# A clear behind every indirect transfer, and two pairs' scatters dealt out between the sends of the expert blocks

## The chip, the cores and the metric

The kernel runs on one core of one Trainium2 chip. What counts is the device time of one execution in microseconds (us). Three runs of the kernel before took 1144.95, 1146.06 and 1147.72 us; the median is 1146.06.

## What is computed

The input is 4096 tokens of width 128 (16 sequences of 256). They first go through an encoder of eight layers, behind a layer norm and with a residual around it: linear attention with 16 heads, then a feed-forward part of width 512, each followed by a layer norm. A mixture of experts follows, again behind a layer norm and with a residual:

```python
xn = layernorm(x) * gamma + beta
probs = softmax((xn @ router_w.T) / 1.5)      # 8 experts
w, idx = top_k(probs, 2)                      # each token goes to 2 experts
y_e = silu(xn @ W1[e]) @ W2[e]                # 128 -> 512 -> 128
out = sum over the 2 experts of w * y_e, + x
```

The change touches only the mixture of experts and the last work of the encoder that runs beside it.

## The kernel before, in words

The tokens are cut into eight units `u` of 512 (four tiles `t` of 128 each), and two units make a pair `p` (0 to 3). The pairs form two groups, (0, 1) and (2, 3). The experts are not computed for every token. Each normalized token row is written twice, once for each of its two experts, to a place in a DRAM array `xs` that is sorted by expert; this is done by **scatters**, indirect transfers from GpSimd (POOL) with one row for each of 128 tokens (L790). Eight of them belong to a unit (two experts `k`, four tiles), so there are 64. The sorted array is then worked off in **blocks** of 128 rows that have one expert each. There are 78 blocks: 0 to 8 need pair 0, 9 to 38 pairs 0 and 1, 39 to 47 pairs up to 2, and 48 to 77 all four.

For a block `b` the engines do the following, each in its own loop over the blocks, in program order:

- SyncE (SP) loads the weights `w1` of the block's expert (`load_weights`, L442) and the rows (`load_block`, L456) into a ring of 8 buffers. Ahead of the first block of a pair it waits until all scatters up to this pair have landed (`sent`), and it runs ahead of the block only as far as the ring allows.
- TensorE (PE) transposes the rows (`flip_block`, L1815) two blocks ahead, multiplies by W1 (`block_up`, L1825) one block ahead, and by W2 (`block_down`, L1842).
- ScalarE (ACT) writes the transposed rows with gamma and beta (`block_features`, L1025) and does the silu (L1019).
- VectorE (DVE) scales the result by the token's weight (`block_result`, L1480 and L1481) into one of 22 buffers (`YB`). For block 22 and up it first waits until the buffer's earlier contents have been sent.
- POOL sends the 128 result rows with an indirect transfer to the tokens' places in a DRAM array `ys` (`send_block`, L797).

At the end SP loads `ys`, VectorE adds it to the residual (`add_results`), and SP stores the output.

Between the blocks the engines prepare the later pairs. Which block's turn a step is put behind is written out by hand in each engine's loop: statistics of the outer residual (`stack_moments`, `sum_moments` on VectorE; `stack_inv` L704 and L705, `sum_inv` L711 to L714 on POOL), `outer_residual` on VectorE (L1254, L1259), transposes of the token features on TensorE (`flips`), the router (`logits`, `routing`, `slots`, `weights`, `table` on VectorE, `rank` on TensorE, `exponentials` on ScalarE), and the rows to scatter (`token_rows` on ScalarE, L996). The last unit pair of the last encoder layer also still needs its second layer norm: `inv_std2(LAST, 3, h)` on POOL (L602 to L607), then `norm2(LAST, 3, h)` on ScalarE (L899), then `last_residual` on VectorE. An engine carries out its list strictly in order, so a step that waits holds up everything behind it on that engine.

On POOL the order is: 32 scatters of pairs 0 and 1, with `sum_inv(1)` behind the eighth and `stack_inv(4)`, `stack_inv(5)` behind the 24th; `inv_std2(LAST, 3, 0)`, `sum_inv(2)`, `inv_std2(LAST, 3, 1)`; then the sends, with 16 scatters of pair 2 in one piece before send 8, `stack_inv` of units 6 and 7 before send 14, `sum_inv(3)` before send 22, 16 scatters of pair 3 before send 33, and `keep_inv` (L777 to L780) before sends 50, 53, 56 and 59. A scatter waits for `slot_done` (VectorE's `weights` of its pair) and `xrow_done` (ScalarE's `token_rows` of its unit).

`link(ins)` stands behind a POOL instruction whose result the next one needs: it adds one to a semaphore at the instruction's end, and POOL waits for that value before it goes on.

Of the kernel before, what the change touches and what calls it, by code (L numbers as in the profile page):

```python
# [27 lines left out]
P = 128  # L28
# [5 lines left out]
T = 4  # L34
# [29 lines left out]
FILLS = LAYERS - 2  # L64
# [42 lines left out]
def build(nc, x, rows, cols, wqkv, wo, w1, w2, router, out):  # L107
    ctx = ExitStack()
    with ctx:
# [382 lines left out]
        def _(pool):  # L492
# [119 lines left out]
            def inv_std2(l, s, h):  # L612
                inv_std(2 + h, mv2_done, var2_done, pow2_done, rstd2_done, upto(l, s, h, base=8),
                        x2_done, upto(l, s - 1, h, base=8))
# [93 lines left out]
            def sum_inv(p):  # L708

                pool.wait_ge(mvg_done, 2 * p + 2)  # L710
                g.tensor_scalar(g_neg[p][:, :], f_mv[1][p][:, :, 0], -1.0, 0.0, ALU.mult, ALU.add)  # L711
                link(g.tensor_scalar(n_var[p][:, :], f_mv[1][p][:, :, 1], 1.0 + EPS, EPS * EPS, ALU.mult, ALU.add))
                link(g.tensor_tensor(n_std[p][:, :], n_var[p][:, :], half8[:, :], ALU.pow))
                g.tensor_tensor(n_shift[p][:, :], n_std[p][:, :], g_neg[p][:, :], ALU.mult).then_inc(std_done, 1)  # L714
# [60 lines left out]
            def keep_inv(p):  # L775
# [3 lines left out]
                g.tensor_tensor(g_shift[p][:, :], g_std[p][:, :], g_neg[p][:, :], ALU.mult)  # L779
                g.tensor_scalar(g_one[p][:, :], g_std[p][:, :], 1.0, 1.0, ALU.mult, ALU.add).then_inc(fin_ready, 1)  # L780

            def scatter(u, k):

                if u == 0 and k == 0:
                    pool.wait_ge(filled, 16 * FILLS)
                pool.wait_ge(slot_done, u // 2 + 1)
                pool.wait_ge(xrow_done, u + 1)
                for t in range(T):
                    at = (u % 2) * T + t
                    g.indirect_dma_start(  # L790
                        out=xs, out_offset=bass.IndirectOffsetOnAxis(ap=slot_i[u // 2][:, k, at:at + 1], axis=0),
                        in_=xrow[u % XROW][:, k, t, :], in_offset=None).then_inc(sent[u % XROW], 16)

            def send_block(b):

                pool.wait_ge(y_done, b + 1)
                g.indirect_dma_start(  # L797
                    out=ys, out_offset=bass.IndirectOffsetOnAxis(ap=y_row[:, b % YB:b % YB + 1], axis=0),
                    in_=y_slot(b % YB), in_offset=None,
                    bounds_check=2 * TOKENS - 1, oob_is_err=False).then_inc(y_sent[b % YB], 16)  # L800

            inv_std1(LAST, 3, 0)
            inv_std1(LAST, 3, 1)
# [15 lines left out]
            scatter(3, 0)  # L819
            scatter(3, 1)  # L820
            inv_std2(LAST, 3, 0)
            sum_inv(2)
            inv_std2(LAST, 3, 1)
            for b in range(N_BLOCKS):
                if b == 8:
                    for u in (4, 5):
                        scatter(u, 0)
                        scatter(u, 1)
                elif b == 14:
                    stack_inv(6)  # L830
                    stack_inv(7)
                elif b == 22:
                    sum_inv(3)
                elif b == 33:
                    for u in (6, 7):
                        scatter(u, 0)
                        scatter(u, 1)
                elif b in (50, 53, 56, 59):
                    keep_inv((b - 50) // 3)
                send_block(b)  # L840

        @block.scalar
        def _(act):
# [68 lines left out]
            def norm2(l, s, h):  # L913
                wait(act, rstd2_done, upto(l, s, h, base=8))
                scale_rows(2 + h, s2[h], s2[h], x2_done)
# [129 lines left out]
            block_features(1)  # L1045
            for b in range(N_BLOCKS):
                silu(b)
                if b in (11, 12):
                    norm2(LAST, 3, b - 11)
                if b + 2 < N_BLOCKS:  # L1050
                    block_features(b + 2)
                if b == 5:
                    feature_rows(4)
                    feature_rows(5)
                elif b == 8:
                    token_rows(4)
                elif b == 9:
                    exponentials(2)
                elif b == 10:
                    token_rows(5)  # L1060
                elif b == 29:
                    feature_rows(6)
                    feature_rows(7)
                elif b == 31:
                    token_rows(6)
                elif b == 32:
                    token_rows(7)
                elif b == 34:
                    exponentials(3)
                elif b in range(61, 61 + 2 * HALVES, 2):  # L1070
                    keep_sum((b - 61) // 2)
# [3 lines left out]
        def _(dve):  # L1075
# [188 lines left out]
            def sum_moments(u):  # L1264

                dve.wait_ge(outer_done, u + 1)
                half_moments(1, u, x_all, mvg_done)
# [79 lines left out]
            def last_residual(u):  # L1347

                dve.wait_ge(x2_done, upto(LAST, u // 2, u % 2, base=8))
                for kind, op in ((R_GIN, ALU.mult), (R_BIN, ALU.add)):  # L1350
                    r = row[:, LAYERS % 2, kind:kind + 1, :].to_broadcast([P, T, P])
                    ins = d.tensor_tensor(res_a[:, u], s2[u % 2][:, :, :] if kind == R_GIN else res_a[:, u], r, op)
                    if kind == R_GIN:
                        link(ins)
                ins.then_inc(z_done, 1)
                dve.wait_ge(z_done, u - T + 1)
# [4 lines left out]
            def logits(p):  # L1361

                k = p % 2
                dve.wait_ge(std_done, p + 1)
                if p == 0:
                    dve.wait_ge(rb_done, 1)
                link(d.tensor_tensor(offset[k][:, :, :], over_experts(n_shift[p][:, :]),
                                     r_bias[:, 1:2, :].to_broadcast([P, 2 * T, EXPERTS]), ALU.mult))
                link(d.tensor_tensor(offset[k][:, :, :], offset[k][:, :, :],
                                     r_bias[:, 0:1, :].to_broadcast([P, 2 * T, EXPERTS]), ALU.add))  # L1370
                dve.wait_ge(r_mm, p + 1)
                link(d.tensor_tensor(raw[:, :, :], ps(1)[:, 0:2 * T * EXPERTS].rearrange("p (t e) -> p t e", t=2 * T),
                                     over_experts(n_std[p][:, :]), ALU.mult))
                link(d.tensor_tensor(raw[:, :, :], raw[:, :, :], offset[k][:, :, :], ALU.add))
                link(d.tensor_reduce(mx[:, :], raw[:, :, :], AX.X, ALU.max))
                link(d.tensor_tensor(rel[:, :, 0:EXPERTS], raw[:, :, :], over_experts(mx[:, :]), ALU.subtract))
# [143 lines left out]
            for b in range(N_BLOCKS):  # L1520
                block_result(b)
                if b in (1, 2):
                    outer_residual(b + 3)
                elif b in (3, 4):
                    sum_moments(b + 1)
                elif b == 7:
                    logits(2)
                elif b == 8:
                    routing(2)
                elif b == 10:  # L1530
                    slots(2)
                    weights(2)
                elif b == 11:
                    table(2)
                elif b in (13, 14):
                    last_residual(b - 7)
                elif b in (15, 16):
                    stack_moments(b - 9)
                elif b in (22, 23):
                    outer_residual(b - 16)  # L1540
                elif b in (24, 25):
                    sum_moments(b - 18)
                elif b == 31:
                    logits(3)
                elif b == 32:
                    routing(3)
                elif b == 34:
                    slots(3)
                    weights(3)
                elif b == 35:  # L1550
                    table(3)
                elif b >= N_BLOCKS - 3:
                    add_results(b - N_BLOCKS + 3)
# [5 lines left out]
        def _(pe):  # L1559
# [300 lines left out]
            flip_block(1)  # L1860
            block_up(0)
            for b in range(N_BLOCKS):
                if b in (4, 28):
                    u = 4 if b == 4 else 6
                    flips(u)
                    flips(u + 1)
                if b + 2 < N_BLOCKS:
                    flip_block(b + 2)
                if b + 1 < N_BLOCKS:
                    block_up(b + 1)  # L1870
                if b in (10, 34):
                    rank((10, 34).index(b) + 2)
                block_down(b)
                if b in (5, 29):
                    router_product(2 if b == 5 else 3)

# [39 lines left out]
```

## Time and profile before

| | us |
|---|---|
| median of three runs | 1146.06 |
| the profiled execution | 1148.57 |
| its span in the trace | 1146.8 |
| TensorE busy | 1022.3 (89%) |
| ScalarE busy | 841.4 (73%) |
| POOL busy | 796.8 (69%) |
| VectorE busy | 795.8 (69%) |
| first scatter starts | 908.8 |
| last send starts | 1129.7 |

Busy time is what the engine's own rows add up to; a DMA that an engine only issues is not in it, except for POOL's indirect transfers, whose rows (`DMA_INDIRECT`) last as long as POOL works on them. The transfer itself comes after that row. The encoder takes the first 900 us or so; everything that the change touches lies behind.

### The profile page before, as it was taken

The numbers are of one execution on the slowest core, as the hardware profiler recorded it, in microseconds if no ns is written. First come the engines' busy times: TensorE is split into PE (matmuls) and PEld (weight loads), VectorE is DVE, ScalarE is ACT, GpSimd is POOL, SyncE is SP. The second block draws the span as 40 slices with busy tenths as digits, with TensorE's granted clock in tenths as the row PEclk, the third lists the DMA queues.
The fourth block names the chain that finished last, engine by engine and source line by source line (L and its number), as shares of the span: only waits on it lengthen the run. The fifth ranks groups of instructions, "written<-read, shape, count | busy, mean of one in ns | idle before, by whom it ended". The sixth has DMA issues, their size and how long they took to land.

```text
span 1146.8 us, 26779 instructions
## 1 busy us (share of the span) xinstructions
PE 1022.3 (89%) x7766; PEld 958.1 (84%) x7766; DVE 795.8 (69%) x2770; ACT 841.4 (73%) x1621; POOL 796.8 (69%) x1207
## 2 busy tenths in 40 slices
PE   5799999999988999999799999999999838987993
PEld 4698898999887989989698988899998728987983
DVE  6867677788766877877577777777789965453114
ACT  6777788788777878888688888878886736654572
POOL 5958777667665766676467666766767777776772
PEclk9999999999998999999999999999999859989997
DMA  4100010070025002500520052006000345654685
GB/s 130 47 1 15 28 39 2 15 161 10 2 65 113 11 1 60 117 10 15 98 67 11 15 94 78 2 15 126 29 2 1 89 136 167 200 153 140 200 249 162
DMA packets 85180, 82.50 MB, mean 72 GB/s; under 512 B 6779, under 2 KB 65791, under 8 KB 85024
## 3 DMA queue, kind: packets, MB, share of 16 engines
q1 hardware_dynamic: 80480, 72.18, 24.5%
q0 software_dynamic: 4544, 8.47, 2.1%
q8 instruction: 70, 1.15, 0.4%
q14 instruction: 86, 0.70, 0.2%
HBM read 45.15 MB, written 29.44 MB: 65 GB/s over the span
## 4 chain that ended last, share of the span: by engine, by line
PE 41%; DVE 24%; issue 14%; POOL 9%; ACT 6%; DMA 3%; SPq 3%; DVEq 0%; POOLq 0%; ACTq 0%
PE ps L1676 10%; PE ps L1610 6%; DVE stat L1082 5%; PE ps L1616 4%; PE ps L1642 4%; PE ps L1842 3%; PE ps L1825 3%; PE ps L1564 3%; ACT s L899 3%; PE ps L1566 3%; PE ps L1565 3%; DVE kt L1115 3%; DVE x_lo L1163 2%; DVE kv L1126 2%; DVE mv L1086 2%
## 5 line engine op out<-in xcount | busy, mean ns | idle before, releaser
L899 ACT ACTIVATE s<-s,shift,rstd 128x128 f32<-128x128 f32 x512 | 210.3, 482 | 62.3 <-POOL shift L607 62.2
L1676 PE MATMUL ps<-this_w,hid 128*128 128x128 f32 x2048 | 249.0, 278 | 1.9 <-issue 1.9
L1676 PEld LDWEIGHTS ps<-this_w,hid 128*128 128x128 f32 x2048 | 240.5, 195 | 2.5 <-issue 2.5
L882 ACT ACTIVATE hid<-ps,col 128x512 f32<-128x512 f32 x256 | 157.0, 684 | 9.7 <-PE ps L1566 9.3
L605 POOL TENSOR_TENSOR rstd<-var,neg_half 128x4 f32<-128x4 f32 x136 | 144.0, 1059 | 20.9 <-POOL var L603 17.6
L644 POOL TENSOR_TENSOR res_a<-s,row 128x512 f32<-128x512 f32 x60 | 76.8, 1279 | 78.4 <-ACT s L899 78.4
L1564 PE MATMUL ps<-x_hi,this_w 128*128 128x512 f32 x256 | 110.6, 432 | 4.2 <-DVE x_lo L1163 4.2
L1082 DVE BATCH_NORM_STATS2 stat<-s 128x6 f32<-128x128 f32 x512 | 110.2, 277 | 0.3 <-issue 0.3
L602 POOL TENSOR_SCALAR shift<-mv 128x4 f32<-128x4 f32 x136 | 28.6, 210 | 117.5 <-DVE mv L1086 114.3
L1566 PE MATMUL ps<-x_hi,this_w 128*128 128x512 f32 x256 | 102.2, 399 | 0.0
L1565 PE MATMUL ps<-x_lo,this_w 128*128 128x512 f32 x256 | 102.0, 399 | 0.0
L632 POOL TENSOR_TENSOR res_f<-res_f,row 128x512 f32<-128x512 f32 x64 | 92.2, 1441 | 10.7 <-POOL res_f L630 9.4
L1842 PE MATMUL ps<-heads,hid 128*128 x624 | 87.2, 284 | 8.8 <-DVE kt L1481 4.8
L1616 PE MATMUL ps<-ident,s 128*128 128x128 f32 x480 | 74.5, 278 | 22.8 <-ACT s L899 22.8
L1610 PE MATMUL ps<-kv,heads 128*128 128x144 f32 x512 | 72.4, 295 | 18.5 <-DVE x_lo L1163 15.3
L1842 PEld LDWEIGHTS ps<-heads,hid 128*128 128x128 f32 x624 | 78.9, 198 | 10.8 <-issue 10.4
L1480 DVE COPY y_row<-xblk 128x1 int32<-128x1 int32 x78 | 11.9, 153 | 109.0 <-PE ps L1842 107.3
L630 POOL TENSOR_TENSOR res_f<-s,row 128x512 f32<-128x512 f32 x64 | 82.6, 1290 | 5.9 <-DVE s L1175 3.6
L1610 PEld LDWEIGHTS ps<-kv,heads 128*128 128x128 f32 x512 | 66.0, 193 | 23.7 <-issue 20.1
L1175 DVE TENSOR_TENSOR s<-ps,res_f 128x512 f32<-128x512 f32 x64 | 43.9, 687 | 59.6 <-PE ps L1676 59.6
L1616 PEld LDWEIGHTS ps<-ident,s 128*128 128x128 f32 x480 | 56.2, 142 | 30.0 <-ACT s L899 25.1
L790 POOL DMA_INDIRECT xs<-xrow,slot_i x64 | 63.1, 986 | 25.7 <-issue 18.2
(217 smaller groups left out, 2762.3 us busy)
## 6 DMA issues: line engine op xcount, KB each, us to landing
xs<-pad SPq DMA_DIRECT2D x6, 2925.0 KB, 17.2
res_a<-w SPq DMA_DIRECT2D x39, 256.0 KB
xblk<-xs SPq DMA_DIRECT2D x78, 65.0 KB
raw_w<-w SPq DMA_DIRECT2D x18, 256.0 KB, 7.2
row<-rows SPq DMA_DIRECT2D x9, 512.0 KB, 5.0
this_w<-next_w SPq DMA_DIRECT2D x8, 512.0 KB, 3.5
this_qkv<-next_qkv SPq DMA_DIRECT2D x7, 384.0 KB, 2.6
scaled_w<-w SPq DMA_DIRECT2D x10, 256.0 KB
```

The lines of the kernel that those rows point to most:

```text
L605: g.tensor_tensor(rstd[i][:, :], var[i][:, :], neg_half[:, :], ALU.pow).then_inc(pow_sem, 1)
L632: g.tensor_tensor(res_f[h][:, :, :], res_f[h][:, :, :], rows_of(R_B1, lw), ALU.add).then_inc(resf_done, 1)
L882: a.activation(hid[h][:, c, :], ps(3 + h + c), ACT.Gelu, bias=col[:, bass.ds(lw * FF + (C_C1 + c), 1)]).then_inc(hid_done, 1)
L899: ins = a.activation(dst[:, t, :], src[:, t, :], ACT.Identity, bias=shift[i][:, t:t + 1], scale=rstd[i][:, t:t + 1])
L1082: ins = d.bn_stats(stat[i][:, t, :], src[:, t, :])
L1564: t_.matmul(out_, a_hi, b_hi, start=True, stop=False)
L1565: t_.matmul(out_, a_hi, b_lo, start=False, stop=False)
L1566: return t_.matmul(out_, a_lo, b_hi, start=False, stop=True)
L1610: ins = t_.matmul(bank[h][:, t // 2, (t % 2) * KVW:(t % 2 + 1) * KVW], qt[h][:, t * P:(t + 1) * P], kv[h][:, t // 2, :], start=True, stop= ...
L1616: ins = t_.transpose(ps(b)[:, t * P:(t + 1) * P], src[:, t, :], ident[:, :])
L1676: ins = t_.matmul(ps(3 if h == 0 else 6)[:, t * P:(t + 1) * P], hid[h][:, c, t * P:(t + 1) * P], this_w2[:, c, :], start=c == 0, stop=c == ...
L1842: ins = t_.matmul(ps(6 + b % 2)[:, 0:P], hid[b % 2][:, 0, c * P:(c + 1) * P], w2_all[:, bass.ds(expert, 1), c, :], start=c == 0, stop=c == ...
```

## The change

Two things are done. A function `pause` clears a 128x128 part of a buffer that is no longer used (`scaled_qkv`), under `link`; it stands behind every scatter and every send. And the scatters of pairs 2 and 3 are no longer issued in two pieces of 16: one scatter follows each of the sends 7 to 22 (pair 2) and 24 to 39 (pair 3). With it several steps move to earlier blocks: on POOL `inv_std2(LAST, 3, 1)` before `sum_inv(2)`, `stack_inv` of units 6 and 7 from 14 to 5, `sum_inv(3)` from 22 to 13; on ScalarE `norm2` of the last pair from 11 and 12 to 2 and 3 and pair 3's rows from 29 to 34 to 19 to 23; on VectorE and TensorE the steps that go with them.

```diff
--- before.py
+++ after.py
@@ -779,17 +779,31 @@
                 g.tensor_tensor(g_shift[p][:, :], g_std[p][:, :], g_neg[p][:, :], ALU.mult)
                 g.tensor_scalar(g_one[p][:, :], g_std[p][:, :], 1.0, 1.0, ALU.mult, ALU.add).then_inc(fin_ready, 1)
 
+            def pause():
+
+                link(g.memset(scaled_qkv[:, 0:P], 0.0))
+
+            def scatter_tile(u, k, t):
+
+                if t == 0:
+                    if u == 0 and k == 0:
+                        pool.wait_ge(filled, 16 * FILLS)
+                    pool.wait_ge(slot_done, u // 2 + 1)
+                    pool.wait_ge(xrow_done, u + 1)
+                at = (u % 2) * T + t
+                g.indirect_dma_start(
+                    out=xs, out_offset=bass.IndirectOffsetOnAxis(ap=slot_i[u // 2][:, k, at:at + 1], axis=0),
+                    in_=xrow[u % XROW][:, k, t, :], in_offset=None).then_inc(sent[u % XROW], 16)
+                pause()
+
             def scatter(u, k):
 
-                if u == 0 and k == 0:
-                    pool.wait_ge(filled, 16 * FILLS)
-                pool.wait_ge(slot_done, u // 2 + 1)
-                pool.wait_ge(xrow_done, u + 1)
                 for t in range(T):
-                    at = (u % 2) * T + t
-                    g.indirect_dma_start(
-                        out=xs, out_offset=bass.IndirectOffsetOnAxis(ap=slot_i[u // 2][:, k, at:at + 1], axis=0),
-                        in_=xrow[u % XROW][:, k, t, :], in_offset=None).then_inc(sent[u % XROW], 16)
+                    scatter_tile(u, k, t)
+
+            def scatter_part(p, i):
+
+                scatter_tile(2 * p + i // (2 * T), i // T % 2, i % T)
 
             def send_block(b):
 
@@ -798,6 +812,7 @@
                     out=ys, out_offset=bass.IndirectOffsetOnAxis(ap=y_row[:, b % YB:b % YB + 1], axis=0),
                     in_=y_slot(b % YB), in_offset=None,
                     bounds_check=2 * TOKENS - 1, oob_is_err=False).then_inc(y_sent[b % YB], 16)
+                pause()
 
             inv_std1(LAST, 3, 0)
             inv_std1(LAST, 3, 1)
@@ -819,25 +834,21 @@
             scatter(3, 0)
             scatter(3, 1)
             inv_std2(LAST, 3, 0)
+            inv_std2(LAST, 3, 1)
             sum_inv(2)
-            inv_std2(LAST, 3, 1)
             for b in range(N_BLOCKS):
-                if b == 8:
-                    for u in (4, 5):
-                        scatter(u, 0)
-                        scatter(u, 1)
-                elif b == 14:
+                if b == 5:
                     stack_inv(6)
                     stack_inv(7)
-                elif b == 22:
+                elif b == 13:
                     sum_inv(3)
-                elif b == 33:
-                    for u in (6, 7):
-                        scatter(u, 0)
-                        scatter(u, 1)
                 elif b in (50, 53, 56, 59):
                     keep_inv((b - 50) // 3)
                 send_block(b)
+                if 7 <= b < 7 + 4 * T:
+                    scatter_part(2, b - 7)
+                elif 24 <= b < 24 + 4 * T:
+                    scatter_part(3, b - 24)
 
 
         @block.scalar
@@ -1045,8 +1056,8 @@
             block_features(1)
             for b in range(N_BLOCKS):
                 silu(b)
-                if b in (11, 12):
-                    norm2(LAST, 3, b - 11)
+                if b in (2, 3):
+                    norm2(LAST, 3, b - 2)
                 if b + 2 < N_BLOCKS:
                     block_features(b + 2)
                 if b == 5:
@@ -1058,14 +1069,14 @@
                     exponentials(2)
                 elif b == 10:
                     token_rows(5)
-                elif b == 29:
+                elif b == 19:
                     feature_rows(6)
                     feature_rows(7)
-                elif b == 31:
+                elif b == 20:
                     token_rows(6)
-                elif b == 32:
+                elif b == 21:
                     token_rows(7)
-                elif b == 34:
+                elif b == 23:
                     exponentials(3)
                 elif b in range(61, 61 + 2 * HALVES, 2):
                     keep_sum((b - 61) // 2)
@@ -1524,6 +1535,8 @@
                 elif b in (3, 4):
                     sum_moments(b + 1)
                 elif b == 7:
+                    stack_moments(6)
+                    stack_moments(7)
                     logits(2)
                 elif b == 8:
                     routing(2)
@@ -1532,22 +1545,20 @@
                     weights(2)
                 elif b == 11:
                     table(2)
+                elif b in (5, 6):
+                    last_residual(b + 1)
                 elif b in (13, 14):
-                    last_residual(b - 7)
+                    outer_residual(b - 7)
                 elif b in (15, 16):
-                    stack_moments(b - 9)
-                elif b in (22, 23):
-                    outer_residual(b - 16)
-                elif b in (24, 25):
-                    sum_moments(b - 18)
-                elif b == 31:
+                    sum_moments(b - 9)
+                elif b == 20:
                     logits(3)
-                elif b == 32:
+                elif b == 21:
                     routing(3)
-                elif b == 34:
+                elif b == 23:
                     slots(3)
                     weights(3)
-                elif b == 35:
+                elif b == 24:
                     table(3)
                 elif b >= N_BLOCKS - 3:
                     add_results(b - N_BLOCKS + 3)
@@ -1860,7 +1871,7 @@
             flip_block(1)
             block_up(0)
             for b in range(N_BLOCKS):
-                if b in (4, 28):
+                if b in (4, 18):
                     u = 4 if b == 4 else 6
                     flips(u)
                     flips(u + 1)
@@ -1868,10 +1879,10 @@
                     flip_block(b + 2)
                 if b + 1 < N_BLOCKS:
                     block_up(b + 1)
-                if b in (10, 34):
-                    rank((10, 34).index(b) + 2)
+                if b in (10, 23):
+                    rank((10, 23).index(b) + 2)
                 block_down(b)
-                if b in (5, 29):
+                if b in (5, 19):
                     router_product(2 if b == 5 else 3)
```

## Rows read from the trace of the kernel before

**Rows 1.** Busy time in one stretch: PE, PEld, DVE, ACT, POOL; granted clock, DMA share, GB/s.
```profile
1050.00:1100.00 50.00, 44.51 (x380) 43.83 (x379) 9.45 (x46) 26.09 (x53) 39.53 (x46) 0.97 0.63 188
```

**Rows 2.** Waits from 850 us on: engine, line <- releaser: us in total, times, longest.
```profile
DVE y_row L1480 <- PE ps L1842: 107.3, 64, 8.3
...
PE ps L1815 <- DMA xblk<-xs: 20.5, 8, 9.0
...
DVE res_a L1254 <- POOL f_std L705: 6.3, 1, 6.3
```

**Rows 3.** The chain that ended last: start us, us, what.
```profile
931.70 2.36 DMA xs<-xrow,slot_i
...
1056.24 2.52 DMA xs<-xrow,slot_i
1059.05 1.81 DMA xblk<-xs
...
1129.67 2.48 DMA ys<-hid,y_row
```

**Rows 4.** The two lines' instructions: duration ns min/median/max, first and last start.
```profile
L790 POOL DMA_INDIRECT xs<-xrow,slot_i x64: 954/958/1366, 908.8 to 1056.2; - x64
...
L797 POOL DMA_INDIRECT ys<-kt,y_row x32: 966/972/1090, 963.0 to 1121.5; - x32
```

**Rows 5.** Timeline of POOL, 954 to 964 us: start, us, what [idle before <-releaser].
```profile
954.85 0.95 POOL L790 DMA_INDIRECT xs<-xrow,slot_i  x1 [0.30 <-issue]
955.83 0.22 POOL L602 TENSOR_SCALAR shift<-mv 128x4 f32<-128x4 f32 x1
...
957.50 0.20 POOL L607 TENSOR_TENSOR shift<-shift,rstd 128x4 f32<-128x4 f32 x1
958.24 0.20 POOL L711 TENSOR_SCALAR g_neg<-f_mv 128x8 f32<-128x8 f32 x1 [0.54 <-DVE f_mv L1239]
...
963.05 1.09 POOL L797 DMA_INDIRECT ys<-kt,y_row  x1 [0.55 <-DVE kt L1481]
```

**Rows 6.** Timeline of POOL around a `keep_inv`, 1077 to 1083 us.
```profile
1077.95 0.98 POOL L797 DMA_INDIRECT ys<-kt,y_row  x1 [0.30 <-issue]
1079.00 0.19 POOL L777 TENSOR_SCALAR g_one<-f_mv 128x8 f32<-128x8 f32 x1
...
1081.76 1.09 POOL L797 DMA_INDIRECT ys<-kt,y_row  x1 [0.37 <-issue]
```

**Rows 7.** Timeline of POOL: a clear at the start, a scatter behind `sum_inv(1)`.
```profile
0.79 0.20 POOL L495 MEMSET ident<- 128x128 f32 x1 [0.29 <-POOLq L1910]
...
922.12 1.09 POOL L790 DMA_INDIRECT xs<-xrow,slot_i  x1 [0.51 <-issue]
```

**Rows 8.** Timeline: a scatter and a send with the VectorE instructions that release them.
```profile
974.81 0.16 DVE L1434 TENSOR_TENSOR xrow<-ex,total 128x4 f32<-128x4 f32 x1
975.25 0.96 POOL L790 DMA_INDIRECT xs<-xrow,slot_i  x1 [2.12 <-DVE xrow L1434]
...
1117.88 0.34 DVE L1481 TENSOR_SCALAR kt<-ps,xblk 128x128 f32<-128x128 f32 x1
...
1118.99 0.97 POOL L797 DMA_INDIRECT ys<-kt,y_row  x1 [1.41 <-DVE kt L1481]
```

**Rows 9.** Timeline of ScalarE: the silus of blocks 2, 4 and 7.
```profile
947.76 0.60 ACT L1019 ACTIVATE hid<-ps 128x512 f32<-128x512 f32 x1 [1.25 <-PE ps L1825]
...
951.59 0.60 ACT L1019 ACTIVATE hid<-ps 128x512 f32<-128x512 f32 x1 [0.43 <-PE ps L1825]
...
961.19 0.60 ACT L1019 ACTIVATE hid<-ps 128x512 f32<-128x512 f32 x1 [0.43 <-PE ps L1825]
```

**Rows 10.** Timeline of VectorE: one unit's `sum_moments`.
```profile
954.16 0.85 DVE L1236 BATCH_NORM_STATS2 f_stat<-x_all 128x6 f32<-128x128 f32 x4
955.04 0.38 DVE L1239 BATCH_NORM_AGGREGATE f_mv<-f_stat 128x2 f32<-128x6 f32 x4
```

**Rows 11.** The page's costliest groups: busy us, mean ns of one, idle before.
```profile
L605 POOL TENSOR_TENSOR rstd<-var,neg_half 128x4 f32<-128x4 f32 x136 | 144.0, 1059 | 20.9 <-POOL var L603 17.6
```

## The prediction

> **What bounds the kernel now.** I read the stretches first [rows 1]: between 1050 and 1100 us TensorE is busy 44.5 of 50 us and POOL (GpSimd) 39.5 of 50, so the second half of the block phase is paced by TensorE with POOL not far behind. The waits from 850 us on [rows 2] say what TensorE itself lacks: its block transposes (L1815) waited 20.5 us in 8 times for `xblk`, the rows that the scatters have put in place, and VectorE waited 107 us for TensorE. The chain of waits [rows 3] names who is behind those 8 waits: twice it goes from a POOL scatter (L790) through its landing to the load of a block, for block 0 (scatter at 931.70) and for block 48 (scatter at 1056.24, load at 1059.05); it ends with POOL's last send at 1129.67 and 17.1 us of loading, adding and storing to the end of the span, 1146.8. The groups of the two lines [rows 4] give the size of POOL's queue: 64 scatters and 78 sends, 142 indirect transfers of some 0.96 us each, with about 0.30 us of "issue" between them. 142 x 1.27 = 180 us of the 221 us from the first scatter (908.8, [rows 4]) to the last send. POOL has about 40 us to spare over the whole tail, of which its other work takes some 25. Anything that adds more than about 0.1 us to each transfer makes POOL the bound.
>
> **The clear, step by step.** After an indirect transfer POOL's next instruction starts 0.03 to 0.07 us later (954.85 + 0.95 to 955.83 in [rows 5]; 1077.95 + 0.98 to 1079.00 in [rows 6]). A clear of 128x128 took 0.20 us [rows 7]. Through `link` the sequencer then waits for it, and only then lets the next transfer go. How long a transfer takes to start once its semaphore comes is in [rows 8]: the scatter at 975.25 began 0.28 us after the VectorE write that released it had ended (974.81 + 0.16 = 974.97); the send at 1118.99 began 0.77 us after its own (1117.88 + 0.34 = 1118.22). 
> So a scatter's period goes from 1.26 to 0.96 + 0.07 + 0.20 + 0.28 = 1.51 us, a send's from 1.27 to 0.97 + 0.07 + 0.20 + 0.77 = 2.01 us, and a dealt pair (send, clear, scatter, clear) takes 3.52 us. Bounds: nothing at all, if the clear fits into the 0.30 us of "issue" that are there anyway; 2.0 us for both kinds, if the scatter too pays 0.77. I take 1.51 and 2.01, since each has a row of its own kind. A gain from the clear by itself has no row that speaks for it: the first transfer behind a POOL instruction took 1.09 us, not less (922.12 in [rows 7]).
>
> *The Trainium skill, "Perfetto Trace Analysis", section on the DMA instruction by SWDGE, has an instruction decoded and pushed into the wait queue before its semaphores are satisfied, so that decoding lies under the wait. The scatter's 0.28 us agrees; the send's 0.77 us does not. By that rule alone a send too would cost 0.28 us after the clear; this is the first rival below.*
>
> **The 32 scatters of the first two pairs.** They run from 908.84 to 954.85 with other work twice between them. Each gap grows by 0.25, each of the three ends by 0.27. The 16th, on which block 0 hangs, moves from 931.70 by 3.8 us; block 0 and what follows move with it. The 32nd moves by 7.7 us to 962.6.
>
> **The moved normalization.** `norm2(LAST, 3, h)` goes on ScalarE from blocks 11 and 12 to 2 and 3. It waits for `inv_std2(LAST, 3, h)`, which POOL does only behind the 32 scatters: 955.83 to 957.70 before [rows 5], now 963.8 to 965.7, the second one 967.6. ScalarE reaches it after the silu of block 2, at 947.76 [rows 9] + 3.8 + 0.6 = 952.2, and stands in order there; the silus of blocks 3 and up are queued behind. Two normalizations of 1.64 us, and the silu of block 4 comes at about 970.5 instead of 951.59, 19 us late. That is a new stall of TensorE (15 of the 19 us are new even beside the clears' 3.8). Next, `sum_inv(2)` stands before send 0 and waits for VectorE's sums of block 4's turn: the result about 2.4 us after the silu (0.60 of silu, a TensorE product of 1.06 and the hops, an estimate), 972.9, statistics of 0.85 and their aggregation [rows 10] to 974.5, and 2.5 us of `sum_inv` (958.24 to 960.70, [rows 5], four instructions). Send 0 starts at 977.5 instead of 963.05 [rows 5].
>
> **POOL from send 0 on.** It has nothing to wait for but itself, with one exception:
> sends 0 to 4, 5 x 2.01: 987.6. `stack_inv(6)`, (7), two additions of 0.20 and two powers of 1.06 ([rows 11], the same form) with hops: 2.7, to 990.3; their input (VectorE at block 7, silu 979 + 2.9 + 2.4) is there by 984.5. Sends 5 and 6: send 7 starts at 994.8. The first dealt scatter needs `slot_done` for pair 2: 974.97 [rows 8], which was 13.8 us after the silu of block 7 (961.19, [rows 9]); now 979 + 13.8 + 2.4 for the stack moments put ahead of the logits = 995.2, in time for 996.3. Six pairs, 21.1: 1015.9. `sum_inv(3)`, 2.5: 1018.4. Ten pairs, 35.2: 1053.6. Send 23: 1055.6. Sixteen pairs, 56.3: send 40 starts at 1111.9, and the last scatter at 1109.9.
> Then 37 sends of 2.01, 74.4, and four `keep_inv`. One of these lengthened its gap from 1.27 to 3.81 us (1077.95 to 1081.76, [rows 6]); with the clear it is 0.98 + 0.27 + 0.08 + 2.40 + 0.37 = 4.10, 2.1 over a send, 8.3 for four. The last send starts at 1111.9 + 74.4 + 8.3 = 1194.6.
>
> **TensorE beside it.** Blocks follow each other every 1.90 us where nothing is lacking, and POOL needs 3.52 us for each of 16 blocks in two stretches. Block 48 may be loaded only when all 64 scatters have landed: 1109.9 + 2.5 [rows 3] = 1112.4, load at 1112.7 instead of 1059.05, 53.7 us late. TensorE, at block 46 by about 1075, then stands for about 40 us. If TensorE alone set the end, the last send would be at 1129.67 + 53.7 = 1183.3; POOL is later by 11 us, so POOL sets it. Block 39 is held up only by 3 us (the 16th dealt scatter starts at 1051.6). The stalls of before that the new order takes away do go: VectorE's wait for `f_std` (6.3 us, [rows 2]) and the wait for block 48 as it was; what is late next is the same block 48, by much more. The two added normalizations of VectorE's order (`last_residual` at 5 and 6, `stack_moments` at 7) only trade places and are counted above.
>
> **Sum.** Last send 1194.6, plus 17.1 for the unchanged end: span 1211.7. The profiled execution lasted 1148.57, 1.8 over its span: 1213.5. It was 2.5 us above the median of the runs, 1146.06, so the time to expect is **1211 us**, 5.7% slower.
>
> **Rivals.**
> (1) *A send after the clear starts as fast as a scatter, 0.28 us.* Then a send is 1.52 and a pair 3.02: last scatter at 1093.1, block 48 loaded at 1095.9, 36.9 us late, and TensorE again sets the end (POOL would be done at 1159): 1146.06 + 36.9 = 1183. For it: the scatter's row. Against: all sends released by VectorE show 0.77. Chance 0.2.
> (2) *Both kinds pay 0.77.* Then each transfer is 2.0, a pair 4.0: the 32nd scatter is 23 us late instead of 7.7, send 0 at 991, the last scatter at 1139, the last send at 1223: 1240. For it: `link` may put the wait where it stops the sequencer. Against: 975.25. Chance 0.12.
> (3) *The clear is free* (it fills the 0.30 us). Then only the order is left: `norm2` still waits on ScalarE until 957.7, send 0 at 969, and POOL, with pairs of 2.53 us, issues the last scatter at 1070 instead of 1056.24: 1160. For it: the 0.30 is idle time. Against: the clear and the waiting come one after the other. Chance 0.08. That the clear doesn't separate anything is in this case too.
> (4) *Not slower.* The clear takes the place of "issue" and also hides the start of the next transfer, so that a period falls from 1.26 to about 1.0. From (3)'s last scatter at 1070, 0.25 us less on each of the roughly 70 transfers ahead of it that wait for nothing else gives 1052, earlier than 1056.24: about 1142. It decides from a period of 1.05 down. Against: no transfer behind a POOL instruction was shorter than 0.96. Chance 0.04.
> The forecast keeps 0.56.
>
> **Range and chances.** The forecast with its neighbours (1) and (2) holds 0.88; the range takes in the two far ends nearly whole: 1178 to 1242. Less than 0.2% (2.3 us) from 1146 is what a measurement of this kernel can't tell from no change; only a mixture of (3) and (4) falls there, 0.02. Faster 0.04, slower 0.94.
>
> **What would show it.** POOL rows: a 0.20 us clear behind each of 142 transfers, scatters 1.5 us apart in the first 32, sends 2.0 apart at the end with no wait for VectorE. ScalarE: an idle time of 13 us or so before the L899 row of block 2, released by POOL. SP: loads of blocks 47 and 48 tens of us apart, block 48 near 1113. TensorE's clock at half speed after that stall. It would be wrong if sends come closer than 1.6 us, if ScalarE doesn't wait at block 2, or if the last send waits for VectorE.

## The result, and the profile after

The changed kernel takes 1210.91 us (median of 8 runs, 1209.11 to 1212.18) against 1146.23 us for the kernel before in the same comparison: 1.0566 times the time, 95% interval 1.0549 to 1.0583. The span of its profiled execution is 1210.7 us. The forecast was 1211 us, 5.7% slower.

The first view answers to [rows 1]: busy time of PE, PEld, DVE, ACT and POOL in a stretch, granted clock, DMA share, GB/s.

```profile
1050.00:1100.00 50.00, 22.19 (x195) 21.62 (x193) 4.95 (x24) 12.13 (x23) 34.48 (x59) 0.80 0.33 99
1075.00:1112.00 37.00, 0.00 (x0) 0.00 (x0) 0.14 (x1) 0.00 (x0) 25.14 (x43) 0.57 0.10 32
1112.00:1120.00 8.00, 7.45 (x46) 7.46 (x47) 0.82 (x4) 2.69 (x6) 4.90 (x9) 0.66 0.65 195
1120.00:1190.00 70.00, 56.27 (x490) 55.05 (x488) 17.44 (x68) 40.05 (x88) 45.69 (x77) 0.94 0.57 174
```

TensorE, 44.5 of 50 us busy before, does half of that in the first stretch and nothing at all from 1075 to 1112. POOL has only 25 of those 37 us busy and is still the engine that everything waits for: the rest of its time are the gaps ahead of its transfers. The waits from 850 us on [rows 2] show the same from both sides; the columns are us in total, times, longest.

```profile
DVE y_row L1491 <- PE ps L1853: 160.0, 62, 41.3
...
PE ps L1826 <- DMA xblk<-xs: 56.1, 8, 37.9
POOL ys L811 <- POOL scaled_qkv L784: 46.5, 60, 0.8
...
POOL xs L794 <- POOL scaled_qkv L784: 16.1, 58, 0.3
POOL g_neg L711 <- DVE f_mv L1250: 8.9, 1, 8.9
```

TensorE's wait for block rows went from 20.5 to 56.1 us in the same 8 times. The two POOL lines are new: a send (L811) or scatter (L794) waits for the clear (L784, `scaled_qkv`). 46.5 us over 60 sends are 0.78 each, 16.1 us over 58 scatters 0.28 each. The timeline of POOL shows the pattern twice, in the first scatters and where a scatter follows each send; a row is start, us, what, and in brackets the idle time ahead of it with its releaser.

```profile
914.14 0.96 POOL L794 DMA_INDIRECT xs<-xrow,slot_i  x1 [0.28 <-POOL scaled_qkv L784]
915.10 0.22 POOL L784 MEMSET scaled_qkv<- 128x128 f32 x1
915.60 0.97 POOL L794 DMA_INDIRECT xs<-xrow,slot_i  x1 [0.28 <-POOL scaled_qkv L784]
...
1106.53 0.98 POOL L811 DMA_INDIRECT ys<-res_f,y_row  x1 [0.77 <-POOL scaled_qkv L784]
1107.50 0.24 POOL L784 MEMSET scaled_qkv<- 128x128 f32 x1
1108.01 0.97 POOL L794 DMA_INDIRECT xs<-xrow,slot_i  x1 [0.28 <-POOL scaled_qkv L784]
1108.98 0.22 POOL L784 MEMSET scaled_qkv<- 128x128 f32 x1
1109.98 0.98 POOL L811 DMA_INDIRECT ys<-res_f,y_row  x1 [0.77 <-POOL scaled_qkv L784]
1110.94 0.24 POOL L784 MEMSET scaled_qkv<- 128x128 f32 x1
1111.95 0.97 POOL L811 DMA_INDIRECT ys<-res_f,y_row  x1 [0.77 <-POOL scaled_qkv L784]
```

From start to start, a scatter is 1.46 us (914.14 to 915.60), a pair 3.45 (1106.53 to 1109.98), a send 1.97 (1109.98 to 1111.95). Before it was 0.96 to 0.98 and 0.30 for both kinds [rows 5, 6].

The timeline of ScalarE after the silu of block 2 (the silu is L1030 here, `norm2` L910) shows the second stall:

```profile
950.57 0.60 ACT L1030 ACTIVATE hid<-ps 128x512 f32<-128x512 f32 x1 [0.97 <-PE ps L1836]
964.45 1.65 ACT L910 ACTIVATE s<-s,shift,rstd 128x128 f32<-128x128 f32 x4 [13.28 <-POOL shift L607]
...
966.35 0.58 ACT L1030 ACTIVATE hid<-ps 128x512 f32<-128x512 f32 x1
966.82 1.64 ACT L910 ACTIVATE s<-s,shift,rstd 128x128 f32<-128x128 f32 x4
...
968.80 0.60 ACT L1030 ACTIVATE hid<-ps 128x512 f32<-128x512 f32 x1
```

And the chain of waits (start, us, what), which answers to [rows 3]: from the last scatter to the load of block 48, and at its end the last send.

```profile
1108.01 2.47 DMA xs<-xrow,slot_i
1110.77 1.73 DMA xblk<-xs
...
1193.89 2.11 DMA ys<-hid,y_row
...
1201.49 5.02 DMA xt_lo<-ys
```

The last scatter moved from 1056.24 to 1108.01, the load of block 48 from 1059.05 to 1110.77, and the last send from 1129.67 to 1193.89. The end behind it, 16.8 us, is about as long as before (17.1).

Between the load and the last sends this view goes through TensorE up to 1165, which looks as if TensorE set the time until then. The other rows say that it did not: from send 40 (1109.98) on no send had to wait for its block. Eight of them have VectorE as releaser in the profile, but with the same 0.77 us behind their clear as the others, and their own results had been there for microseconds. VectorE's last result, for send 77, came 14 us before that send:

```profile
1179.65 0.34 DVE L1492 TENSOR_SCALAR hid<-ps,xblk 128x128 f32<-128x128 f32 x1
...
1193.89 0.97 POOL L811 DMA_INDIRECT ys<-hid,y_row  x1 [1.08 <-issue]
```

### The profile page after: what moved, and what is told of

Its sections match the earlier page's. It is cut to its first block, busy times and chain, and to the rows that moved or that the text cites. A ratio compares the mean times of both kernels' runs of the same rounds, so it can differ in the third digit from the quotient of the medians.

```text
span 1210.7 us, 26998 instructions
## 1 busy us (share of the span) xinstructions
PE 1023.9 (85%) x7766; PEld 960.3 (79%) x7766; DVE 794.6 (66%) x2770; ACT 841.4 (69%) x1621; POOL 828.0 (68%) x1349
## 4 chain that ended last, share of the span: by engine, by line
PE 39%; DVE 23%; POOL 15%; issue 15%; ACT 5%; DMA 1%; SPq 1%; POOLq 0%; DVEq 0%; ACTq 0%
PE ps L1687 10%; PE ps L1621 5%; DVE stat L1093 5%; POOL xs L794 4%; PE ps L1627 4%; PE ps L1653 3%; PE ps L1853 3%; PE ps L1836 3%; POOL ys L811 3%; PE ps L1577 3%; PE ps L1576 3%; PE ps L1575 3%; DVE kt L1126 3%; ACT s L910 3%; DVE x_lo L1174 2%
## 5 line engine op out<-in xcount | busy, mean ns | idle before, releaser
L910 ACT ACTIVATE s<-s,shift,rstd 128x128 f32<-128x128 f32 x512 | 210.3, 482 | 76.7 <-POOL shift L607 76.3
L1036 ACT ACTIVATE eq<-ps,col 128x128 f32<-128x128 f32 x78 | 35.5, 455 | 90.0 <-PE ps L1826 90.0
L1826 PE MATMUL ps<-ident,xblk 128*128 128x128 f32 x78 | 23.0, 295 | 69.4 <-DMA xblk<-xs 56.1
```

What stands on the lines that cost most here:

```text
L910: ins = a.activation(dst[:, t, :], src[:, t, :], ACT.Identity, bias=shift[i][:, t:t + 1], scale=rstd[i][:, t:t + 1])
```

## The experiments

All times are medians beside runs of the kernel before on the same chip; the ratio is to these.

### The clears alone, and the order alone

The kernel before with the clears, its scatters in their two old pieces:

```diff
+            def pause():
+                link(g.memset(scaled_qkv[:, 0:P], 0.0))
             def scatter(u, k):
...
                         in_=xrow[...], in_offset=None).then_inc(sent[u % XROW], 16)
+                    pause()
             def send_block(b):
...
+                pause()
```

> The kernel before with the linked clear behind every scatter and send, the scatters in their two old pieces. Theory (POOL's queue is the bound, each clear costs a scatter 0.20 us and a send 0.70 us, as the changed kernel showed: periods 1.46 and 1.97 us): the last scatter moves from 1056 to about 1086, and from there 45 sends of 1.97 us and the keep steps put the last send near 1182, so about 1197 us, most of the whole loss. Rival A (the new order is what costs, since a scatter after each send makes block 48 wait for send 39): the clears alone would cost only what they push block 48, about 30 us, 1175 us, with TensorE setting the end. Rival B (TensorE's low clock after the long stall costs, not POOL): about 1165 us.

1201.00 us, ratio 1.0479 (1.0462 to 1.0497). The last scatter started at 1082.8, 3 us before the expected 1086, and the last send at 1181.8, as the theory said. Both rivals are out: without the new order the clears already make 54 of the 65 us.

The changed kernel with nothing in `pause`:

```diff
             def pause():
-                link(g.memset(scaled_qkv[:, 0:P], 0.0))
+                pass
```

> The changed kernel without the clears: only the new order. Theory: norm2 at block 2 waits on ScalarE for POOL (inv_std2, about 957.7), send 0 at about 969 instead of 963, and 16 pairs of 2.53 us put the last scatter at about 1070 instead of 1056: 1160 us, slower than before by 14 us though nothing is added. Rival (the new order pays when the clears are gone, since the two 8 us stalls of before at blocks 27 and 47 go): 1130 to 1138 us. Rival (neutral): 1146 us.

1162.99 us, ratio 1.0135 (1.0118 to 1.0152). The last scatter started at 1071.0. Below are the row of `norm2` in ScalarE's timeline and, from SP's queue, the loads of blocks 45 to 47 (one row of three) and of block 48:

```profile
958.34 1.65 ACT L910 ACTIVATE s<-s,shift,rstd 128x128 f32<-128x128 f32 x4 [9.60 <-POOL shift L607]
```

```profile
1047.23 1.37 SPq L456 DMA_DIRECT2D xblk<-xs  x3
...
1073.60 0.33 SPq L456 DMA_DIRECT2D xblk<-xs  x1
```

ScalarE stands 9.6 us for POOL, and block 48 is loaded 26 us after block 47. So the order by itself loses 16 us. VectorE's wait of 6.3 us for `f_std` is gone, but ScalarE's 9.6 us are new, and TensorE's wait for block 48 grew from 5.3 to 16.6 us. The single losses, 54 and 16, add up to 70 us, a little more than the 65 of the whole change. The last scatter doesn't explain this: it moved by 27 and 15 us alone and by 52 together. The last of the experiments comes back to it.

### What a clear costs: the clear, or the wait for it

Each clear waits for the one before it, which has long ended, and nothing waits for a clear that was just issued:

```diff
-                link(g.memset(scaled_qkv[:, 0:P], 0.0))
+                if steps[0]:
+                    pool.wait_ge(p_step, steps[0])
+                steps[0] += 1
+                g.memset(scaled_qkv[:, 0:P], 0.0).then_inc(p_step, 1)
```

> The changed kernel, but each clear waits for the clear before it, and nothing waits for a clear right behind it, so POOL's sequencer can prepare the next transfer under the running one. Theory (most of a send's price is its preparation, 0.77 us, exposed by the wait; the clear itself is only 0.22 us): both periods about 1.42 us, the last scatter at about 1089 instead of 1108, TensorE sets the end again, about 1177 us. Rival (a clear costs by being there, with or without the wait, because it empties POOL's pipeline): 1205 to 1211 us. Rival (without the wait it hides in the 0.30 us of issue): 1160 us.

1170.42 us, ratio 1.0208 (1.0191 to 1.0225), against 1211 with the wait and 1163 with no clears. Its timeline of POOL in the dealt part (L814 is the send, L797 the scatter, L787 the clear):

```profile
1042.11 0.96 POOL L797 DMA_INDIRECT xs<-xrow,slot_i  x1 [0.17 <-issue]
1043.08 0.22 POOL L787 MEMSET scaled_qkv<- 128x128 f32 x1
1043.46 0.98 POOL L814 DMA_INDIRECT ys<-kt,y_row  x1 [0.17 <-issue]
1044.43 0.24 POOL L787 MEMSET scaled_qkv<- 128x128 f32 x1
1044.83 0.97 POOL L797 DMA_INDIRECT xs<-xrow,slot_i  x1 [0.17 <-issue]
```

The clear lasts as long as before, and both kinds of transfer start 0.17 us after it, less than the 0.28 and 0.77 with a wait and less than the 0.30 between two transfers. A period is 1.35 to 1.37 us where I had expected 1.42, and so the last scatter came at 1077.5 and not 1089; I put the 7 us between 1170 and the expected 1177 down to that. Of the 48 us between 1163 and 1211, 40.5 are the wait and 7.4 the clears. The rival that a clear costs by being there is out. The rival that it hides in the 0.30 us is largely true: of its 0.22 us only 0.09 lengthen a period of 1.26, and 1170 is not much farther from that rival's 1160 than from my 1177.

What the wait holds up can be seen in the rows. Each send has a register instruction of its own (`MOVE`, 29 ns) in POOL's queue, and the scatters have none. The first line below is the changed kernel's for the send at 1113.92, the second is this run's for the send at 1043.46 (duration in ns min/median/max, first and last start):

```profile
L811 POOLq MOVE  x1: 29/29/29, 1113.2 to 1113.2; - x1
L814 POOLq MOVE  x1: 29/29/29, 1042.0 to 1042.0; - x1
```

In the changed kernel it starts where the clear at 1112.92 ends (1112.92 + 0.23), 0.7 us ahead of its send. With the late wait it starts 1.5 us ahead of its send, before the scatter at 1042.11 and the clear behind that have begun. That the `MOVE` belongs to the bounds check is the reading of the prediction; no run leaves the bounds check out.

A clear of 128x1, linked:

```diff
-                link(g.memset(scaled_qkv[:, 0:P], 0.0))
+                link(g.memset(scaled_qkv[:, 0:1], 0.0))
```

> The changed kernel with a clear of 128x1 in place of 128x128, linked as before. Theory: the clear takes 0.10 instead of 0.22 us, the start of the next transfer stays 0.28 (scatter) and 0.77 us (send); 142 x 0.12 us on the path, about 1194 us. Rival (the size is without effect, the price is all in the wait): 1209 to 1211 us.

1195.93 us, ratio 1.0430 (1.0412 to 1.0447). The view of one line, here the clear's (duration in ns min/median/max), beside its timeline:

```profile
L784 POOL MEMSET scaled_qkv<- x142: 112/120/153, 906.9 to 1176.0; 128x1 f32 x142
```

```profile
1087.76 0.12 POOL L784 MEMSET scaled_qkv<- 128x1 f32 x1
1088.65 0.98 POOL L811 DMA_INDIRECT ys<-res_f,y_row  x1 [0.77 <-POOL scaled_qkv L784]
```

The clear is 0.10 us shorter, the 0.77 us stay. 142 x 0.10 = 14 us of the 15 that were gained: with the clears in place, nearly all that POOL's queue saves reaches the end.

### Who pays for the wait: the instruction behind it

The changed kernel with the clears behind only one kind. Behind the sends:

```diff
                     in_=xrow[...], in_offset=None).then_inc(sent[u % XROW], 16)
-                pause()
```

> The changed kernel with the clears behind the 78 sends only. Theory (each clear costs by what is queued behind it: a transfer behind a clear starts after 0.28 us if a scatter, 0.77 us if a send): a pair is 0.97 + 0.22 + 0.28 + 0.96 + 0.30 = 2.73 us, a send alone 1.97; last scatter at about 1080 (1071 with no clears, 1108 with all), POOL's last send later than TensorE would set it: about 1179 us. Rival (each of the 142 clears costs the same 0.34 us): 78 of them, 1189 us.

1181.22 us, ratio 1.0303 (1.0287 to 1.0319). Behind the scatters:

```diff
                     bounds_check=2 * TOKENS - 1, oob_is_err=False).then_inc(y_sent[b % YB], 16)
-                pause()
```

> The changed kernel with the clears behind the 64 scatters only. Theory: in the dealt part each of these clears has a send behind it, which pays 0.77 us: a pair is 0.97 + 0.30 + 0.96 + 0.22 + 0.77 = 3.22 us; last scatter at about 1100, block 48 waits for it and TensorE sets the end, POOL being done before: about 1191 us, more than with the clears behind the sends though there are fewer. Rival (the same 0.34 us for each clear): 64 of them, 1185 us, less than with the sends' clears.

1190.13 us, ratio 1.0382 (1.0366 to 1.0398). POOL's timeline in the dealt part of the first (sends are L810) and of the second (sends L811):

```profile
1050.10 0.97 POOL L794 DMA_INDIRECT xs<-xrow,slot_i  x1 [0.28 <-POOL scaled_qkv L784]
1051.37 0.98 POOL L810 DMA_INDIRECT ys<-kt,y_row  x1 [0.30 <-issue]
1052.33 0.24 POOL L784 MEMSET scaled_qkv<- 128x128 f32 x1
1052.85 0.97 POOL L794 DMA_INDIRECT xs<-xrow,slot_i  x1 [0.28 <-POOL scaled_qkv L784]
```

```profile
1060.84 0.98 POOL L811 DMA_INDIRECT ys<-kt,y_row  x1 [0.77 <-POOL scaled_qkv L784]
1062.13 0.96 POOL L794 DMA_INDIRECT xs<-xrow,slot_i  x1 [0.31 <-issue]
1063.09 0.22 POOL L784 MEMSET scaled_qkv<- 128x128 f32 x1
1064.09 0.98 POOL L811 DMA_INDIRECT ys<-kt,y_row  x1 [0.77 <-POOL scaled_qkv L784]
```

A pair, with one clear in both, takes 2.75 us in the first and 3.25 in the second, and the last scatter starts at 1080.3 and 1097.8. From send 0 to the last scatter the kernel without clears took 98.2 us (972.8 to 1071.0), the first of these two 107.8 (from 972.5) and the second 119.2 (from 978.6). So 40 clears, 32 of them ahead of a scatter, cost 9.6 us there, and 31 clears, nearly all ahead of a send, 21.0: 0.24 and 0.68 us each. What a clear costs is decided by the instruction queued behind it. This, and not the two total times, excludes one price for every clear. All clears of the second kernel lie ahead of block 48, and its last sends wait for VectorE, that is for TensorE's blocks (1.62 us at 1165.58); in the first kernel the last sends follow their clears by 0.77 us. So where the clears stand counts in the totals too.

### Where the order goes wrong, and a better one

Without clears, the last pair's 16 scatters in one piece behind send 22:

```diff
                 send_block(b)
                 if 7 <= b < 7 + 4 * T:
                     scatter_part(2, b - 7)
-                elif 24 <= b < 24 + 4 * T:
-                    scatter_part(3, b - 24)
+                if b == 22:
+                    for i in range(4 * T):
+                        scatter_part(3, i)
```

> The new order without clears, but the 16 scatters of the last pair in one piece behind send 22. Theory (in the new order TensorE's 20 us stall before block 48 comes from a scatter having to wait for its send's block): last scatter at about 1049 instead of 1071, block 48 no longer waits, about 18 us less than the new order, POOL about even with TensorE: 1147 us. Rival (the stall moves to another block or to the 22 result buffers): 1155 to 1163 us.

1147.09 us, ratio 1.0013 (1.0000 to 1.0026). SP's loads of blocks 45 to 47 and 48, as in the fence of the order alone:

```profile
1045.33 1.37 SPq L456 DMA_DIRECT2D xblk<-xs  x3
...
1052.54 0.33 SPq L456 DMA_DIRECT2D xblk<-xs  x1
```

The last scatter is at 1046.9, block 48 is loaded at 1052.54 instead of 1073.60, and in the stretch from 1040 to 1060 TensorE has no wait for a load of rows left. The 16 us of the order are gone with this one edit, and the last sends stand 0.30 us apart: POOL sets the end here too.

The same, and the last layer norm later:

```diff
             inv_std2(LAST, 3, 0)
-            inv_std2(LAST, 3, 1)
             sum_inv(2)
+            inv_std2(LAST, 3, 1)
...
-                if b in (2, 3):
-                    norm2(LAST, 3, b - 2)
+                if b in (6, 8):
+                    norm2(LAST, 3, (b - 6) // 2)
...
# POOL: stack_inv 5 -> 12, sum_inv(3) 13 -> 15
# VectorE: last_residual 9, 12; stack_moments 13; outer_residual 18, 19; sum_moments 20, 21;
#   logits(3) 24; routing(3) 25; slots(3), weights(3) 27; table(3) 28
# ScalarE: feature_rows 22; token_rows 24, 25; exponentials(3) 27
# TensorE: flips 21, router_product 22, rank 27
```

> As the run with the last pair's scatters in one piece, and besides norm2 of the last pair at blocks 6 and 8 instead of 2 and 3 on ScalarE, sum_inv(2) again ahead of the second inv_std2, and the steps that hang on them spread over blocks 9 to 28. Theory (the 12 us that ScalarE stands before block 3 push the whole block phase): that stall goes, send 0 is at 963 again, and POOL alone sets the end with 142 transfers of 1.27 us: 1134 to 1138 us, faster than the kernel before. Rival (the preparation of the last pair is late instead and a stall of the same size comes at blocks 24 to 30): 1145 to 1150 us.

1139.42 us, ratio 0.9938 (0.9925 to 0.9952): 0.6% faster than the kernel before, the only one of the kernels here that is. ScalarE's timeline at the moved step, and POOL's last sends:

```profile
957.36 1.65 ACT L911 ACTIVATE s<-s,shift,rstd 128x128 f32<-128x128 f32 x4 [0.78 <-POOL shift L607]
```

```profile
1118.74 0.97 POOL L811 DMA_INDIRECT ys<-hid,y_row  x1 [0.30 <-issue]
1120.02 0.97 POOL L811 DMA_INDIRECT ys<-hid,y_row  x1 [0.30 <-issue]
1121.29 0.97 POOL L811 DMA_INDIRECT ys<-hid,y_row  x1 [0.30 <-issue]
```

The wait of 9.6 us is 0.8, and the last sends stand 0.30 us apart with no wait for VectorE: POOL sets the end even without clears. It is 1 to 5 us slower than I had expected (1134 to 1138); POOL waited 2.2 us ahead of the first dealt scatter and 0.8 us for statistics, which I had not counted. How these share the difference is not measured.

The clears in this order:

```diff
             def pause():
-                pass
+                link(g.memset(scaled_qkv[:, 0:P], 0.0))
```

> The fastest order so far (late norm2, last pair's scatters in one piece), with the linked clears of the change back behind all 142 transfers. Theory (with the clears the time is POOL's queue, whatever the order): 64 x 0.20 + 77 x 0.70 us on top of the last send at 1121, less the few us that POOL waited there: last send near 1182, about 1200 us; the stall of ScalarE at block 3 was worth only some 10 us of the changed kernel's 1211. Rival (the order's stalls are what made the change slow): 1160 to 1175 us.

1202.47 us, ratio 1.0482 (1.0462 to 1.0501). Its last scatter starts at 1064.5, 43 us earlier than in the changed kernel, its last send at 1183.7, only 10 earlier. The stalls of the order have shrunk (ScalarE stands 4.5 us for POOL instead of 13.3, TensorE 4.0 us for block 48 instead of 37.9), and all that this gives under the clears is 8 us.

The clears cost 63 us in this order, 54 in the old and 48 in the order of the change. The sends show why the sums do not fit. From send 0 to the last send the three kernels with all clears took nearly the same time: 215.1 us in the old order (966.72 to 1181.84), 215.3 in the changed kernel (978.62 to 1193.89), 215.5 in this one (968.13 to 1183.66). In these three an order counts only by when it lets send 0 start, whatever TensorE waits for later. Beside the clears the order of the change therefore costs about the 12 us by which its send 0 is later than in the old order (1211 against 1201), and its late block 48, which counts in the 16 us without clears, costs nothing.

## Why the prediction was right

*POOL has 40 us of spare time, and more than about 0.1 us a transfer makes it the bound.* That POOL is the bound with the clears is shown: a tenth of a microsecond off each clear came out as 15 us (the 128x1 clear), and three orders took 215 us from send 0 to the last send. The 0.1 us itself is no fixed line. With 0.09 us more a transfer, the run with late waits, the last sends still waited for VectorE; in the two orders with the last pair's scatters in one piece, POOL set the end with nothing added.

*The clear: 0.07 + 0.20, then 0.28 for a scatter and 0.77 for a send.* The two waits are as read from [rows 8], to the hundredth, though there VectorE was the releaser and here it is POOL itself. The clear itself was sized slightly wrong: it starts at once, not after 0.07 us, and takes 0.22 to 0.24. So periods are 1.46, 1.97 and 3.45 us where 1.51, 2.01 and 3.52 were used, and from send 0 to send 40 POOL took 131.4 us instead of 134.4. The split was tested by taking the waits away: 40 of the 48 us that the clears cost in this order.

*Rival (1): a send starts as fast as a scatter.* It starts 0.77 to 0.79 us behind the clear where the clear is what it waits for, and 0.17 us behind it in the run with late waits. The estimate for this rival was 1183 us, so by it the send's price makes up 28 of the 65 us.

*The rule of the Trainium skill ("Perfetto Trace Analysis", DMA instruction by SWDGE) beside it: decoding and the push into the wait queue come before the semaphores are satisfied.* The scatter's 0.28 us agrees. The send's 0.77 us does not contradict it for the transfer's own instruction, since the rows show the wait at the `MOVE` ahead of it.

*`norm2` at block 2 waits for POOL; the silu of block 4 at 970.5, send 0 at 977.5.* It waited 13.3 us, the silu came at 968.8, send 0 at 978.6. `sum_inv(2)` waited 8.9 us for VectorE's statistics, as forecast. The order alone has the same stall (9.6 us).

*Send 40 at 1111.9, last scatter at 1109.9, block 48 loaded at 1112.7, TensorE idle for about 40 us.* 1110.0, 1108.0, 1110.8 and 37.9 us. The working has a slip of 0.5 us: two sends of 2.01 us after 990.3 give 994.3 for send 7, not 994.8. TensorE's clock fell, too: right after the 37.9 us without work a product of eight that takes 1.06 us took 1.92 us, and the granted clock was 0.50 from 1112 to 1114, its lower level of 1.2 GHz; from 1118 to 1122 it was 1.00. It cost nothing, since POOL was behind anyway.

*The last send at 1194.6, set by POOL, and 17.1 us to the end.* 1193.9 and 16.8. POOL was 2 us early at send 40 and would have been more by the shorter period; that went into two sends near 1126 and the last one, which started 2.3, 3.4 and 2.3 us after the one before instead of 1.97, with no releaser in the profile. I have no cause for these. The last step of the sum was off as well: the profiled execution lasted 1212.49 us, 1.6 us above the median and not 2.5. So that the forecast of 1211 met 1210.91 this closely is luck: a period that was too long, late sends that I had not foreseen and this last step cancel.

*What I left out:* the wait of ScalarE and VectorE for `sum_inv(3)` at block 20, which put 11 us between two silus (1008.8 and 1019.9). Counting only on POOL was enough here because TensorE had to wait for POOL at block 48 in any case; in an order in which POOL is not the bound it could have been a miss.

*Rivals (2) to (4).* A scatter paying 0.77 us, a free clear and a faster period are excluded by the rows. Rival (3)'s number, 1160 us for the order alone, was that of a kernel that was then run: 1163. Its send 0 came at 972.8, not 969, since `sum_inv(2)` waited 9.2 us for VectorE.

## What to carry to other kernels

On an engine that issues a long queue of transfers, a wait right behind each one can cost more than the instruction waited for, by what it keeps the engine from preparing: read the start of a released instruction of each kind from the trace (here 0.28 and 0.77 us) before costing the wait by the instruction waited for (0.22 us). Dealing transfers out between others makes the last of them depend on the last of the others; where a later stage waits for all of them, issuing them in one piece as early as their data allow avoids that (16 us here). And a step moved earlier in one engine's list has to be looked up in the list of the engine that feeds it, or it stands there and holds everything behind it.

## What the runs showed of the hardware

- Two indirect transfers of POOL in a row stood 0.30 us apart, but with an unwaited clear between them each gap was only 0.17 us behind the clear, so such a clear added 0.09 us to a period (1.35 instead of 1.26), much less than its own 0.22. It was still no gain.
- A clear on POOL starts where the row of the indirect transfer before it ends. It lasts 0.22 to 0.24 us for 128x128 and 0.12 us for 128x1.
- The time from the end of what releases a transfer to its start was 0.28 us for a scatter and 0.77 us for a send, the kind that has a `MOVE` ahead of it, whether VectorE or POOL itself was the releaser.
